# Another order in the second trip, two sets of banks for the last batch's scores, and its heads turned in one run

## The diff under test

In the second trip four engines get another order: up and gate pieces and hidden steps ahead of the transposes, moments and value copy; the whole skip (product and sum) after the recurrence on POOL; the key projection ahead of the transposes of batch 2; the logits of group 0 ahead of the first up piece of batch 2; head group 0 ahead of a normalisation, and the last up piece and hidden step after the attention's output. In the last trip the scores of groups 1 and 3 go to the three FFN banks, those of group 2 to `att_ps`, so that a group waits for the reading of the group two before it; the filler matmuls go to `att_ps`; VectorE does hidden piece 6 after the heads, not in the middle of them, and POOL computes the low halves 2 and 3 only after the heads are turned back.

```diff
--- before.py
+++ after.py
@@ -148,11 +148,14 @@
         q_st, k_st = ([even, w_f[m][:, :].bitcast(BF16).rearrange("p (h t) -> p h t", h=H)]
                       for m, even in enumerate((q_even, k_even)))
 
-        ffn_ps = [ctx.enter_context(nc.psum_tensor(f"ffn_ps{n}", [P, 2, T], F32)) for n in range(3)]
+        ffn_all = ctx.enter_context(nc.psum_tensor("ffn_ps", [P, 3, 2, T], F32))
+        ffn_ps = [ffn_all[:, n] for n in range(3)]
         att_ps = ctx.enter_context(nc.psum_tensor("att_ps", [P, 3, 512], F32))
         att_side = ctx.enter_context(nc.psum_tensor("att_side", [P, 512], F32))
         ffn_side = ctx.enter_context(nc.psum_tensor("ffn_side", [P, 512], F32))
         side = [att_side, ffn_side, ffn_side, ffn_side]
+
+        last_scores = (att_ps, ffn_all[:, :, :, :].rearrange("p n a t -> p n (a t)"))
 
         first_down = (ffn_side[:, 0:D], ffn_ps[2][:, 0, :])
 
@@ -463,13 +466,12 @@
                 add_bias(0, first=True)
                 hidden_low(0, 1, 0)
                 norm_rstd(0, 2)
-                skip_scale(2)
 
             def second_trip():
                 for u in range(1, NE // 2):
                     hidden_low(0, 1, u)
                 pool.wait_ge(s_rec, 6)
-                skip_add(2)
+                skip(2)
                 norm_rstd(2, 1)
                 norm_rstd(1, 2)
                 mask(0, 0)
@@ -513,6 +515,8 @@
                 hidden_low(1, b - 1, 1)
                 mask(b, 2)
                 mask(b, 3)
+
+                pool.wait_ge(s_oT, b * 2 + 2)
                 hidden_low(1, b - 1, 2)
                 hidden_low(1, b - 1, 3)
 
@@ -639,17 +643,17 @@
                 high(0, 1, 0)
 
             def second_trip():
+                high(0, 1, 1)
                 tanh(0, 1, 2)
-                copy_hT(0, 2)
-                high(0, 1, 1)
                 tanh(0, 1, 3)
                 high(0, 1, 2)
+                copy_hT(0, 2)
                 high(0, 1, 3)
                 copy_hT(2, 1)
                 max_turned(0)
                 biased(1, 0)
+                biased(1, 1)
                 copy_hT(1, 2)
-                biased(1, 1)
                 exp(0, 0)
                 tanh(0, 2, 0)
                 exp(0, 1)
@@ -854,14 +858,14 @@
                 dve.wait_ge(s_p1, q)
                 v.tensor_tensor(parts[:, 2], qk_r[:, :, :], parts[:, 1], ALU.subtract).then_inc(s_p2, 1)
 
-            def row_max(q, g):
+            def row_max(q, g, src=att_ps):
 
                 hs = slice(head(g, 0), head(g, HG - 1) + 1, 2)
                 dve.wait_ge(s_s, q * N2 + 2 * g + 1)
-                v.tensor_reduce(nmax[:, 1, hs], att_ps[:, 0:2, :].rearrange("p a (h k) -> p (a h) k", k=T), AX.X,
+                v.tensor_reduce(nmax[:, 1, hs], src[:, 0:2, :].rearrange("p a (h k) -> p (a h) k", k=T), AX.X,
                                 ALU.max, negate=True).then_inc(s_max, 1)
                 dve.wait_ge(s_s, q * N2 + 2 * g + 2)
-                v.tensor_reduce(nmax[:, 0, hs], att_ps[:, 2, :].rearrange("p (h k) -> p h k", k=P), AX.X,
+                v.tensor_reduce(nmax[:, 0, hs], src[:, 2, :].rearrange("p (h k) -> p h k", k=P), AX.X,
                                 ALU.max, negate=True).then_inc(s_max, 1)
 
             def max_parts(q):
@@ -1019,15 +1023,15 @@
                 first_parts(0)
                 low(1, 1)
                 first_parts(1)
-                hidden(0, 1, (0, 1))
-                take_v(0)
+                hidden(0, 1, (0, 1, 2, 3))
                 dve.wait_ge(s_x, 48)
                 moments(0, 2, xin)
-                hidden(0, 1, (2, 3))
+                take_v(0)
+
+            def second_trip():
+                hidden(0, 1, (4, 5))
                 normalise(0, 2, xin)
-
-            def second_trip():
-                hidden(0, 1, (4, 5, 6, 7))
+                hidden(0, 1, (6, 7))
                 recurrence(2)
                 row_max(0, 0)
                 dve.wait_ge(s_xbo, 1)
@@ -1051,13 +1055,13 @@
                 part1(1)
                 part2(1)
                 hidden(0, 2, (1,))
+                normalise_heads(0, 0)
                 normalise(0, 3, xin)
-                normalise_heads(0, 0)
                 hidden(0, 2, (2,))
                 normalise_heads(0, 1)
                 take_v(1)
+                residual3(0, x3[0])
                 hidden(0, 2, (3,))
-                residual3(0, x3[0])
                 moments(3, 0, x3[0])
 
             def trip(b, odd, rec=True, load=True):
@@ -1119,10 +1123,10 @@
 
             def last_trip(b, odd):
 
-                row_max(b, 1)
+                row_max(b, 1, last_scores[1])
                 row_max(b, 2)
                 normalise(3, b - 1, x3[1 - odd])
-                row_max(b, 3)
+                row_max(b, 3, last_scores[1])
                 max_parts(b)
                 low(3, b - 1)
                 hidden(1, b - 1, (0, 1))
@@ -1134,10 +1138,9 @@
                 turn_last(b, 0, 0, slice(0, 2), att_side[:, :])
                 turn_back_last(b, 0, 0)
                 turn_last(b, 1, 1, slice(0, 1), ffn_side[:, 0:T])
-                hidden(1, b - 1, (6,))
                 turn_last(b, 2, 1, slice(1, 2), att_side[:, 0:T])
                 turn_back_last(b, 2, 1)
-                hidden(1, b - 1, (7,))
+                hidden(1, b - 1, (6, 7))
                 high_here(b - 1, 3)
 
                 dve.wait_ge(s_xbo, b + 1)
@@ -1255,30 +1258,30 @@
                                         wv_s[:, c], start=(c == 0), stop=(c == KD - 1))
                 ins.then_inc(s_v, 1)
 
-            def scores(q, g, odd):
+            def scores(q, g, odd, dst=att_ps, back=1):
 
                 if g == 0:
                     pe.wait_ge(s_st, q * ST + ST)
                     pe.wait_ge(s_vr, q + 1)
                 else:
-                    pe.wait_ge(s_max, q * N2 + 2 * g - 1)
+                    pe.wait_ge(s_max, q * N2 + 2 * (g - back) + 1)
                 m2 = causal[:, :].unsqueeze(1).to_broadcast([P, 2, P])
                 for j in range(HG // 2):
-                    t_.matmul(att_ps[:, j, :].rearrange("p (h k) -> p h k", h=2)[:, :, P:T], ident_b[:, :], m2,
+                    t_.matmul(dst[:, j, :].rearrange("p (h k) -> p h k", h=2)[:, :, P:T], ident_b[:, :], m2,
                               start=True, stop=False, skip_group_check=True)
                     for hh in range(2):
                         hd = head(g, 2 * j + hh)
-                        ins = t_.matmul(att_ps[:, j, hh * T:(hh + 1) * T], q_st[odd][0:CR, hd, P:T], k_st[odd][0:CR, hd],
+                        ins = t_.matmul(dst[:, j, hh * T:(hh + 1) * T], q_st[odd][0:CR, hd, P:T], k_st[odd][0:CR, hd],
                                         start=False, stop=(hh == 1), skip_group_check=True)
                 ins.then_inc(s_s, 1)
                 if g:
-                    pe.wait_ge(s_max, q * N2 + 2 * g)
+                    pe.wait_ge(s_max, q * N2 + 2 * (g - back) + 2)
                 m4 = causal[:, :].unsqueeze(1).to_broadcast([P, HG, P])
-                t_.matmul(att_ps[:, 2, :].rearrange("p (h k) -> p h k", h=HG), ident_b[:, :], m4,
+                t_.matmul(dst[:, 2, :].rearrange("p (h k) -> p h k", h=HG), ident_b[:, :], m4,
                           start=True, stop=False, skip_group_check=True)
                 for hh in range(HG):
                     hd = head(g, hh)
-                    ins = t_.matmul(att_ps[:, 2, hh * P:(hh + 1) * P], q_st[odd][0:CR, hd, 0:P],
+                    ins = t_.matmul(dst[:, 2, hh * P:(hh + 1) * P], q_st[odd][0:CR, hd, 0:P],
                                     k_st[odd][0:CR, hd, 0:P],
                                     start=False, stop=(hh == HG - 1), skip_group_check=True)
                 ins.then_inc(s_s, 1)
@@ -1388,11 +1391,9 @@
                 up_gate(0, 1, (0, 1, 2, 3))
 
             def second_trip():
-                up_gate(0, 1, (4, 5))
+                up_gate(0, 1, (4, 5, 6, 7))
                 transpose_norm(0, 2)
-                up_gate(0, 1, (6,))
                 input_maps(2)
-                up_gate(0, 1, (7,))
                 down(0, 1, 0)
                 scores(0, 0, 0)
                 down(0, 1, 1)
@@ -1405,12 +1406,12 @@
                 project(1, 0)
                 pe.wait_ge(s_x1, 3)
                 turn_max(0)
+                project(1, 1)
+                pe.wait_ge(s_hi[2], 2)
                 transpose_norm(1, 2)
-                project(1, 1)
-                up_gate(0, 2, (0,))
                 pe.wait_ge(s_qkb, 4)
                 logits_t(0, 0, 0)
-                up_gate(0, 2, (1,))
+                up_gate(0, 2, (0, 1))
                 logits_t(0, 1, 0)
                 weigh_v(0, 0)
                 logits_t(0, 2, 0)
@@ -1418,11 +1419,11 @@
                 weigh_v(0, 1)
                 logits_t(0, 3, 0)
                 weigh_v(0, 2)
-                up_gate(0, 2, (3,))
                 weigh_v(0, 3)
                 pe.wait_ge(s_exp, N2)
                 project_v(1)
```

(11 more changed lines are left out.)

## What the kernel has to compute

```python
def _L0_attn_b_ref(x, Wq, bq, Wk, bk, Wv, bv, Wo, bo):
    ...
    logits = jnp.einsum('bhqd,bhkd->bhqk', q, k) / jnp.sqrt(jnp.float32(D))
    causal = jnp.triu(jnp.ones((Tt, Tt), dtype=bool), 1)
    logits = jnp.where(causal, -jnp.inf, logits)
    attn = jax.nn.softmax(logits, axis=-1)
    out = jnp.einsum('bhqk,bhkd->bhqd', attn, v)
    out = out.transpose(0, 2, 1, 3).reshape(Bb, Tt, C)
    y = jnp.einsum('btc,oc->bto', out, Wo) + bo
    return y

def _L0_ffn_ref(x, W_up, W_gate, W_down):
    ...
    up = jnp.einsum('bsd,ed->bse', x, wu)
    gate = jnp.einsum('bsd,ed->bse', x, wg)
    hidden = jax.nn.silu(up) * gate
    return jnp.einsum('bse,de->bsd', hidden, wd)
x = L0_attn_a_x
x = x + _L0_attn_a_ref(_layernorm(x, axis=-1), ...)
x = x + _L0_ffn_ref(_layernorm(x, axis=-1), ...)
x = x + _L0_attn_b_ref(_layernorm(x, axis=-1), ...)
x = x + _L0_ffn_ref(_layernorm(x, axis=-1), ...)
return x
```

## Baseline

| what | before |
|---|---|
| device time, median of 3 (lowest to highest) | 415.94 us (415.08 to 416.14) |
| profiled execution: its own time, its span | 417.54 us, 415.8 us |
| PE (matmul) busy | 380.6 us, 92% |
| DVE busy | 350.7 us, 84% |
| ACT busy | 175.5 us, 42% |
| POOL busy | 196.4 us, 47% |
| mean granted TensorE clock | 0.992 |

### Its profile

One profiled execution on the slowest core, in us unless ns is written; L12 is line 12 of the kernel. 1 busy time (PEld: TensorE's weight loads), 2 busy tenths in 40 slices (PEclk: granted clock), 3 DMA queues, 4 the chain that ended last, 5 costly groups with the idle time before them and its releaser, 6 DMA issues.

```text
span 415.8 us, 8763 instructions
## 1 busy us (share of the span) xinstructions
PE 380.6 (92%) x3205; PEld 287.0 (69%) x3205; DVE 350.7 (84%) x691; ACT 175.5 (42%) x290; POOL 196.4 (47%) x256
## 2 busy tenths in 40 slices
PE   5888987697999999999999999999999989979887
PEld 2455665465876787768876887688777867657475
DVE  7889789858988999899988998899988876976755
ACT  3872240263328342652248133924174326503513
POOL 6226254046516662485428641775256433721613
PEclk9999999989999999999999999999999999998999
DMA  6900192058005410281009310650037002800000
GB/s 206 324 2 0 43 123 43 3 75 104 2 2 77 79 52 2 42 113 39 12 2 124 49 28 2 84 68 27 2 59 97 28 2 43 112 27 2 2 28 25
DMA packets 23092, 22.39 MB, mean 54 GB/s; under 512 B 2963, under 2 KB 22547, under 8 KB 23059
## 3 DMA queue, kind: packets, MB, share of 16 engines
q1 hardware_dynamic: 23062, 21.99, 30.5%
HBM read 7.08 MB, written 2.10 MB: 22 GB/s over the span
## 4 chain that ended last, share of the span: by engine, by line
PE 37%; DVE 35%; issue 11%; POOL 9%; ACT 5%; DMA 1%; SPq 1%; DVEq 1%; POOLq 0%; ACTq 0%
PE ffn_ps L1222 10%; PE ffn_side L1235 5%; DVE nmax L861 5%; PE att_ps L1247 4%; POOL pexp L433 4%; DVE nmax L864 4%; DVE up L791 3%; PE att_ps L1254 3%; PE att_side L1339 3%; DVE hid L796 3%; DVE h L743 3%; ACT pexp L577 3%; PE att_side L1326 2%; POOL hid_lo L415 2%; POOL rstd L393 2%
## 5 line engine op out<-in xcount | busy, mean ns | idle before, releaser
L415 POOL TENSOR_TENSOR hid_lo<-hid,hid_hi 128x512 f16<-128x512 f32 x63 | 74.1, 1181 | 78.9 <-ACT hid_hi L550 62.9
L545 ACT ACTIVATE th<-ffn_ps,k_tanh 128x512 f32<-128x512 f32 x64 | 44.4, 693 | 83.5 <-PE ffn_ps L1222 60.8
L433 POOL TENSOR_SCALAR_AFFINE_SELECT pexp<-pexp 128x512 f32<-128x512 f32 x64 | 53.4, 861 | 24.9 <-ACT pexp L577 24.9
L791 DVE SCALAR_TENSOR_TENSOR up<-th,ffn_ps 128x512 f32<-128x512 f32 x64 | 43.3, 677 | 19.1 <-ACT th L545 17.5
L550 ACT CAST hid_hi<-hid 128x512 f16<-128x512 f32 x60 | 37.5, 625 | 32.1 <-DVE hid L796 17.3
L577 ACT ACTIVATE pexp<-att_ps 128x1024 f32<-128x1024 f32 x64 | 48.9, 826 | 4.9 <-PE att_ps L1303 4.9
L796 DVE SCALAR_TENSOR_TENSOR hid<-up,ffn_ps 128x512 f32<-128x512 f32 x64 | 43.8, 684 | 5.8 <-PE ffn_ps L1222 1.7
L1235 PE MATMUL ffn_side<-wd_q,hid_hi 128*128 128x256 f16 x192 | 43.5, 273 | 3.6 <-POOL hid_lo L415 2.1
L390 POOL TENSOR_SCALAR vs<-mv 128x2 f32<-128x2 f32 x32 | 6.5, 204 | 78.4 <-DVE mv L737 51.0
L1235 PE MATMUL ffn_side<-wd_q,hid_lo 128*128 128x256 f16 x192 | 43.4, 273 | 0.0
L861 DVE TENSOR_REDUCE nmax<-att_ps 128x4 f32<-128x1024 f32 x32 | 39.0, 1220 | 3.0 <-PE att_ps L1271 3.0
(11 more groups left out here) (212 smaller groups left out, 891.4 us busy)
## 6 DMA issues: line engine op xcount, KB each, us to landing
w_f<-parts SPq DMA_DIRECT2D x48, 128.0 KB, 4.7
q_even<-parts SPq DMA_DIRECT2D x24, 128.0 KB, 4.0
k_even<-parts SPq DMA_DIRECT2D x24, 128.0 KB, 5.2
xin<-in_x SPq DMA_DIRECT2D x8, 256.0 KB, 2.8
out<-x SPq DMA_DIRECT2D x7, 256.0 KB, 2.2
w_f<-in_w_up SPq DMA_DIRECT2D x1, 1024.0 KB, 7.6
w_f<-in_w_gate SPq DMA_DIRECT2D x1, 1024.0 KB, 9.7
w_f<-in_w_down SPq DMA_DIRECT2D x1, 1024.0 KB, 12.2
```

The source lines that it names most:

```text
L415: g.tensor_tensor(hid_lo[:, 2 * u:2 * u + 2], hid[:, u % 2], hid_hi[:, 2 * u:2 * u + 2], ALU.subtract).then_inc(s_hlo[f], 1)
L433: g.affine_select(out=blocks, in_=blocks, compare_op=ALU.is_ge, fill=0.0, base=0, pattern=[[0, HG], [1, P]], channel_multiplier=-1).then_i ...
L545: a.activation(th[:, u % 2], ffn_ps[2 * u % 3][:, :], ACT.Tanh, scale=k_tanh[:, 0:1]).then_inc(s_th[f], 1)
L791: v.scalar_tensor_tensor(up1[:, u % 2], th[:, u % 2], 1.0, ffn_ps[k % 3][:, :], ALU.add, ALU.mult).then_inc(s_up1[f], 1)
```

## Forecast, written ahead of the run

The matrix engine was taken to bound most of the span (380.6 us busy of 415.8), with both changed places chains of waits. Terms 0.8 + 3.2 + 0.5 + 0.5 = 5.0 us gave 411.0 us, range 408.5 to 413.5.

## Timing with the edit

The kernel now needs 0.95% less time.

The changed kernel takes 411.74 us (median of 4 runs, 411.65 to 412.73), the kernel before 415.51 us in the same comparison (median of 4, 414.83 to 416.14). The ratio is 0.9905 with a 95% interval of 0.988 to 0.993: 3.8 us less. The profiled execution of the changed kernel took 412.73 us, with a span of 411.0 us at a mean granted clock of 0.996.

A forecast was written before the change was run, and what follows sets the result against it.

The forecast's parts named there:

- Carried to the end: Loop trips, which have no edit: what the second trip gains is carried to the kernel's end; no size of its own.
- The middle: Second trip: key projection runs in the norm's idle time, logits precede the up piece; first logits 83.3 instead of 86.5, 3.2 us.
- The front: Second trip: hidden steps first remove the gate matmuls' 1.40 us wait, but transposes wait for a later normalisation; 0.8 us gained.
- The late hidden step: Second trip: the hidden step moved late gives back half, within the 3.2 us counted; no size of its own.
- feared wait for the stacks in the first loop trip: First loop trip waits for the stacks as before; part of the strongest opposite case, about 417.5 us, slower given 0.03.
- The scores in two sets of banks: Last trip: VectorE no longer waits 0.32 us per group of scores, about 0.8 us over three; counted as 0.5.
- The fear that the fillers would eat the gain at a low clock: Last trip: filler matmuls ahead of the turned maxima may eat the scores' 0.8 us if the clock is low, so 0.5.
- The heads: Last trip: heads lose the 0.67 us step in their middle, but two hidden steps then precede the residual; 0.5 us left.

## Review

### Why the prediction was right

The time was forecast as 411.0 us and came out as 411.74, against 415.51 before (3.8 us, 0.9% less). The main cause is the order in the middle of the second trip: with only the key projection moved ahead of the transposes, and the logits ahead of the up piece, the kernel took 413.57 us against 416.44 for the kernel before (ratio 0.9945, 0.9928 to 0.9962). The last trip's edits alone gave a ratio of 0.995 (0.9931 to 0.997). Both figures hold a part that is not the work's order but how often the clock fell. In executions with a mean granted clock of 1.000 (full clock, below) the whole change is worth 3.2 us: the middle alone about 1.3, the whole second trip 1.7, the last trip about 0.9. That the forecast came within 0.8 us of the measured time is in part luck: its terms were 1.8 us too large together; 0.6 us of the measured gain came from the clock, for which it had no term, and the kernel before itself measured 415.51 us here and not the 415.94 us that the forecast started from.

**Carried to the end: right.** The forecast was that what the second trip wins passes through the loop, which has no edit. With the second trip's edits alone 2.1 us arrived (414.10 against 416.19 us), 1.7 us at full clock.

**The middle, counted as 3.2 us: the mechanism was right, the size was not.** The forecast replaced the key projection, the transposes and an up piece ahead of the first logits by the trip of the row maxima through the DMA, 3.1 us after its first issue: 83.3 us. The first logits came at 83.31, 3.26 us after the first issue at 80.05. But the 86.5 us from which it was subtracted belonged to one execution. The view by stretches of the kernel before, 78 to 82, 82 to 86.4 and 86.4 to 92 us, with busy times and the granted clock (PEclk):

```profile
78.00:82.00 4.00, 2.14 (x13) 1.39 (x12) 3.37 (x15) 1.10 (x3) 0.89 (x2) 1.00 0.02 4
82.00:86.40 4.40, 4.40 (x19) 3.29 (x19) 1.16 (x2) 1.43 (x3) 0.00 (x0) 0.62 0.02 4
86.40:92.00 5.60, 5.40 (x62) 3.56 (x64) 4.16 (x5) 4.60 (x7) 2.97 (x4) 1.00 0.75 109
```

TensorE was busy for 2.14 us of the first stretch, and then its clock stood at 0.62 on average for 4.4 us. The matmuls of the up piece in there began 0.21 us apart, those after it 0.11 us:

```profile
84.81 0.42 PE L1222 MATMUL ffn_ps<-h1T_hi,wu_q 128*128 128x256 f16 x1
85.03 0.42 PE L1222 MATMUL ffn_ps<-h1T_lo,wu_q 128*128 128x256 f16 x1
...
87.27 0.27 PE L1222 MATMUL ffn_ps<-h1T_lo,wg_q 128*128 128x256 f16 x1
87.37 0.27 PE L1222 MATMUL ffn_ps<-h1T_hi,wg_q 128*128 128x256 f16 x1
```

For 256 columns these are 1.2 and 2.4 GHz. By the Trainium skill, "TensorE: Matmul & The Clock Gate", Part 1, 1.2 GHz is the state of an idle engine and 2.4 GHz that of a busy one; the spacing of the rows agrees with both levels, and here the fall came after TensorE had idled. The same idle time does not bring it in every execution, as the next rows show. The projection alone took 2.81 us there and 1.99 us at full clock. In a trace of the kernel with the last trip's edits alone, whose second trip is as before, TensorE was busy for the same 2.14 us of the first stretch, the clock did not fall, and the first logits came at 85.07:

```profile
78.00:82.00 4.00, 2.14 (x13) 1.39 (x11) 3.39 (x15) 1.10 (x3) 0.89 (x2) 1.00 0.02 4
82.00:86.40 4.40, 4.34 (x34) 3.58 (x34) 2.02 (x3) 2.11 (x4) 0.00 (x0) 1.00 0.02 4
```

```profile
82.24 1.89 PE L1251 MATMUL att_ps<-h2T,wk_s 128*128 128x256 f32 x8
85.07 0.61 PE L1307 MATMUL att_ps<-q_even,k_even 99*128 99x256 bf16 x4
```

So the order is worth 85.07 - 83.31 = 1.8 us there, and 1.4 of the 3.2 us were the low clock of that execution. At the end of the kernel the middle alone gave about 1.3 us at full clock (spans 411.7 to 412.3 us, their middle 411.85, against 413.1 to 413.4).

Was the clock, then, the cause, and not the order? Filling the same wait with eight matmuls, with no new order and as many fillers left out before, held the clock there (first logits at 85.02) and left the median at 416.18 us (ratio 1.0, 0.9979 to 1.0021). That median does not price the clock of the middle by itself, as the clock fell elsewhere (0.78 from 373 to 378 us in its trace, a mean under 1.000 in 8 of 10 executions). What settles it are the executions at full clock. The order gains 3.2 us where the clock plays no part: spans at a clock of 1.000 are 413.1 to 413.4 us before and 409.9 to 410.1 after. The other 0.6 us of the 3.8 in the medians goes with the clock: 33 of 42 later executions of the kernel before had a mean under 1.000, 3 of 9 of the one with the middle alone, and 1 of 4 of the changed kernel. The new order fills the idle stretch (TensorE busy for 3.98 us from 78 to 82 us, before 2.14), but it does not rule the fall out: with the second trip's edits alone the clock stood at 0.69 in that stretch of the trace. Four executions are few, and how often the changed kernel's clock falls stays open.

**The front, counted as 0.8 us: 0.5 alone, less beside the middle.** The forecast was that hidden steps first remove a wait of 1.40 us and pay for it with a later normalisation. Alone the front brought the first scores from 66.52 to 65.87 us, where they waited 0.48 us for the last DMA of the stacks, a limit that the forecast did not see; the span at full clock fell by 0.5 us, in its one execution at that clock, and the medians show no difference (ratio 0.9994, 0.9972 to 1.0015). On top of the middle, front and back together add only 0.3 to 0.5 us at full clock (1.7 against about 1.3).

**The late hidden step, of which the forecast said only that it "gives back half": not settled.** No run has this step alone. DVE's rows of the kernel after at the end of the second trip:

```profile
98.68 0.69 DVE L924 TENSOR_TENSOR x<-att_side,x2b 128x512 f32<-128x512 f32 x1 [1.45 <-PE att_side L1342]
99.61 0.69 DVE L800 SCALAR_TENSOR_TENSOR hid<-up,ffn_ps 128x512 f32<-128x512 f32 x1 [0.24 <-PE ffn_ps L1225]
100.21 0.75 DVE L736 BATCH_NORM_STATS2 stats<-x 128x6 f32<-128x256 f32 x2
```

The moments begin 1.53 us after the residual, where before they began 0.72 us after it (101.91 and 102.63). From the residual to the first difference of the next trip's row maxima the kernel after needs 0.4 us more than the kernel with the middle alone (98.68 to 118.67 against 99.02 to 118.65 us). So the later step costs 0.4 us behind the residual, and the residual itself comes earlier by it and by the front; the two are not told apart. The feared wait for the stacks in the first loop trip did not come: TensorE's rows from 98 to 106 us show no idle time in the trace after (with the middle alone 0.87 us, for this residual).

**The scores in two sets of banks, counted as 0.5 us: 0.35 at full clock.** From the residual at the end of the trip before to the first difference of the maxima before they are turned (`nmax_r`) DVE needs 10.81 us after (362.40 to 373.21). With the second trip's middle alone, whose last trip is as before and ran at full clock, it needs 11.16 us. The forecast counted three waits of 0.32 us as about 0.8 us, though three of them are 0.96. At full clock there were only two, of 0.33 us; the third of the trace before fell into its low clock. Both are gone, and one of 0.41 us stands at the first group in the new banks. In the profiled execution of before, whose clock was at 0.66 from 373 to 378 us, it was 11.58 us. The fear that the fillers would eat the gain at a low clock did not come true in the trace after: the clock was 1.00 there.

**The heads, counted as 0.5 us: 0.8 at full clock.** From that difference to the end of the last residual before the store the kernel needs 36.26 us with the last trip as before (the middle alone) and 35.48 us after. The forecast saw only the hidden step of 0.67 us in the middle of the heads. DVE of the kernel before, and the low half on POOL:

```profile
391.04 0.20 DVE L903 RECIPROCAL rsum<-heads_t 128x8 f32<-128x8 f32 x1
391.28 1.27 DVE L905 TENSOR_TENSOR o<-heads_t,rsum 128x128 f32<-128x128 f32 x1
392.48 0.67 DVE L791 SCALAR_TENSOR_TENSOR up<-th,ffn_ps 128x512 f32<-128x512 f32 x1
```

```profile
391.25 1.15 POOL L415 TENSOR_TENSOR hid_lo<-hid,hid_hi 128x512 f16<-128x512 f32 x1
```

The product of 128x128 took 1.27 us because it began with POOL's low half and ended 0.15 us after it; the next product of this shape in the same trace, at 393.78 with POOL idle, took 0.29 us. The same product after, with the low half held back until the heads are turned:

```profile
387.29 0.29 DVE L909 TENSOR_TENSOR o<-heads_t,rsum 128x128 f32<-128x128 f32 x1
387.83 0.45 DVE L904 STREAM_TRANSPOSE heads_t<-att_side 128x256 f32<-128x256 f32 x1 [0.26 <-PE att_side L1333]
```

It takes 0.29 us. By the Trainium skill, "SBUF — State Buffer", section "SBUF: two separate sides", a VectorE operation with two SBUF inputs and a GpSimd operation that reads SBUF exclude each other for a whole instruction; the trace agrees, 1.27 against 0.29 us. Of 0.98 us there and 0.67 us of the moved step not all arrives: the last heads now wait 0.26 us for TensorE, and both hidden steps stand ahead of the residual, which begins 2.51 us after the last of these products, before 2.07 us. The moved step and the held-back low half were not run apart.

**The sum.** The terms added up to 5.0 us. At full clock the change is worth 3.2 us. Against what was measured alone the middle was counted about 1.9 us too high (1.3 for 3.2), the front 0.3, the scores 0.15, and the heads 0.3 too low. That leaves 3.0 us, 0.2 us less than was measured; by the spans of the kernels with one place each (1.7 and 0.9 us) 0.6 us is left. Executions of one kernel at full clock lie up to 0.6 us apart, and no run settles the rest. The two profiled executions differ by 4.8 us (415.8 and 411.0), which looks like the forecast and is not a confirmation of it: by their spans over the fastest of each kernel, one lost about 2.5 us to a low clock, the other about 1.0 us.

### What to carry to other kernels

Before a duration from one trace goes into a sum, look at the granted clock of that stretch and price it at both levels: here 1.4 of 3.2 us belonged to one execution's clock, and 1.8 us to the order of the work. When the clock comes and goes between executions, compare those of equal mean clock: the medians gave the middle 2.9 us, the executions at full clock 1.3. Work that does not need the awaited value (here a projection) goes into the wait ahead of it, and what starts the next long chain (here the logits) goes ahead of independent work. A fill of the wait by extra matmuls must be judged by the whole kernel, since it moves the code of every loop behind it: here it made the kernel 1.8 us slower (417.98 against 416.19 us).

### What the runs showed of the hardware

Eight extra matmuls ahead of a loop cost 2.3 to 2.9 us at full clock (spans of 415.7 to 416.1 against 413.2 to 413.4 us), though they ran in a wait and let the first logits start no later (84.94 against 85.07 us): TensorE waited 2.12 us where the loop's second pass begins, with three packets on an instruction queue. With eight matmuls left out further ahead the wait was gone and the spans stood at 413.1 us. By the Trainium skill, "Runtime: NRT & Kernel Launch", section "Instruction fetch mechanics", a taken branch whose target is outside the two pages held has to fetch the page first; these two runs agree with it, in that the wait came and went with the place of the loop's code while the eight matmuls in the wait stayed.
